# Decoder layer with a mixture of experts: gate products on rounded parts and remainders, and a new order in the expert stage

## The edit

- The gate weights are kept as a rounded part and a remainder, side by side (`wg_parts`). For each batch and half of the channels one pass multiplies the rounded x2 by both, and one multiplies the remainder of x2 by the rounded part. Remainder times remainder is left out. VectorE sums the two halves while it reads the bank.
- The first gate products stand behind the first two hidden products; the second ones stand two experts further on, and the turning of the second half one expert further on.
- ScalarE writes x2T and its rounded form pair by pair. VectorE makes both residual sums of the second half, and two of its statistics, before the first combine; the rest of the statistics, the root and the offset come earlier among the experts.
- Output layernorms of the first three pairs move from VectorE to ScalarE, with an offset made on GpSimd. The last expert writes its two batches to two banks, each with its own combine; the last store is issued by ScalarE. Two loops are written out.

```diff
--- before.py
+++ after.py
@@ -45,6 +45,7 @@
 EXPERT_BUFS = 4
 HID_BUFS = 4
 ROOT_AT = 7
+LAST_ROOT_AT = 5
 GUESS_AT = 5
 WARM = 6
 AHEAD = 2
@@ -80,6 +81,7 @@
         ffn_hi = sb("ffn_hi", [128, FFN_W], F32R)
         ffn_lo = sb("ffn_lo", [128, FFN_W], F32R)
         wg_sb = sb("wg_sb", [128, C, E])
+        wg_parts = sb("wg_parts", [128, C, 2, E], F32R)
         const_sb = sb("const_sb", [128, CONSTS])
         ident = const_sb[:, IDENT:IDENT + 128]
         block_ones = const_sb[:, BLOCK:BLOCK + 128]
@@ -114,6 +116,7 @@
         three_halves = sb("three_halves", [S, HB])
         minus_one = sb("minus_one", [S, HB])
         offset = sb("offset", [S, HB])
+        final_offset = sb("final_offset", [S, 2])
 
         vT = sb("vT", [128, B, C, S])
         skip_ctx = sb("skip_ctx", [S, B, D])
@@ -149,6 +152,7 @@
         ps_conv, ps_turn = [bank[5], *bank[0:3]], bank[6:8]
         ps_hidden, ps_expert = bank[3:5], [*bank[0:3], bank[5]]
         ps_gates = ps_expert[3], ps_turn[0]
+        ps_last = ps_expert[3], ps_turn[1]
 
 
         ld_w, ld_lora = [sem("ld_wq"), sem("ld_wk"), sem("ld_wvo")], sem("ld_lora")
@@ -156,7 +160,7 @@
             sem("ld_bqk"), sem("ld_bvo"), sem("ld_skip"), sem("ld_mask"), sem("ld_const"))
         ld_x, ld_ctx_rows, ld_ctx_cols = sem("ld_x"), sem("ld_ctx_rows"), sem("ld_ctx_cols")
         first_kM_ready = sem("first_kM_ready")
-        ld_wg, ld_ffn = sem("ld_wg"), sem("ld_ffn")
+        ld_wg, ld_ffn, wg_hi_ready, wg_lo_ready = sem("ld_wg"), sem("ld_ffn"), sem("wg_hi_ready"), sem("wg_lo_ready")
         ld_xT = [sem(f"ld_xT{i}") for i in range(XT_BUFS)]
         ld_toep = [sem(f"ld_toep{i}") for i in range(TOEP_SLOTS)]
         stored = sem("stored")
@@ -190,7 +194,7 @@
         w_hi_ready, w_lo_ready, x2T_split, h_split, skip_ready = (
             sem("w_hi_ready"), sem("w_lo_ready"), sem("x2T_split"), sem("h_split"), sem("skip_ready"))
         h_done, h_ready, expert_done, combined = sem("h_done"), sem("h_ready"), sem("expert_done"), sem("combined")
-        final_ready = sem("final_ready")
+        final_ready, last_ready, final_mean, final_at = sem("final_ready"), sem("last_ready"), sem("final_mean"), sem("final_at")
 
         def half(n):
 
@@ -239,10 +243,11 @@
                         sp.wait_ge(conv_done, NH * n + i + u - TOEP_SLOTS + 1)
                         sp.dma_start(toep_sb[:, u], toep[bass.ds(i + u, 1)].rearrange("o p k m -> (o p) k m")
                                      ).then_inc(ld_toep[u], 16)
-            with sp.Fori(0, B) as b:
+            for b in range(B - 2):
                 sp.wait_ge(final_ready, b + 1)
-                sp.dma_start(out[bass.ds(b, 1)].rearrange("o s d -> (o s) d"),
-                             final[:, bass.ds(b, 1), :].rearrange("s o d -> s (o d)")).then_inc(stored, 16)
+                sp.dma_start(out[b], final[:, b]).then_inc(stored, 16)
+            sp.wait_ge(last_ready, 1)
+            sp.dma_start(out[B - 2], final[:, B - 2]).then_inc(stored, 16)
             sp.wait_ge(stored, 16 * B)
 
 
@@ -332,6 +337,8 @@
             log_variance(B - 1, 1)
             guess_root(B - 1, 1)
             vT_out(B - 1)
+            act.wait_ge(ld_wg, 16)
+            nc.scalar.copy(wg_parts[:, :, 0], wg_sb[:]).then_inc(wg_hi_ready, 1)
             act.wait_ge(ld_ffn, 32)
             for part in range(W_PARTS // 2, W_PARTS):
                 weights_hi(part, 1)
@@ -347,12 +354,19 @@
 
             def x2T_out(n):
 
-                for t in (x2T, x2T_hi):
-                    for q in range(2):
+                for q in range(2):
+                    for t in (x2T, x2T_hi):
                         pair = 2 * n + q
                         act.wait_ge(x2T_done, pair + 1)
                         nc.scalar.copy(t[:].rearrange("p c (b s) -> p c b s", b=B)[:, :, 2 * pair:2 * pair + 2, :],
                                        ps_turn[q][:].rearrange("p (b c s) -> p c b s", b=2, c=C)).then_inc(x2T_ready, 1)
+
+            def final_norm(p):
+
+                act.wait_ge(final_at, p + 1)
+                for u in range(2):
+                    nc.scalar.activation(final[:, 2 * p + u], x2[:, 2 * p + u], ACT.Identity, bias=final_offset[:, u:u + 1],
+                                         scale=rstd[:, u:u + 1]).then_inc(final_ready, 1)
 
             def gate_exponent(n):
                 act.wait_ge(gating, GATING_OPS * n + GATE_SHIFTED)
@@ -374,26 +388,31 @@
                 relu(e, e, e < HID_BUFS)
                 if e == 1:
                     gate_exponent(0)
+            relu(E, 0)
             log_variance(B + 1, HB)
             guess_root(B + 1, HB)
-            relu(E, 0)
             relu(E + 1, 1)
+            x2_norm(1)
             relu(E + 2, 2)
-            x2_norm(1)
             relu(E + 3, 3)
+            relu(E + 4, 4)
             x2T_out(1)
-            for k in range(E + 4, E * B // 2):
+            log_variance(B + 2, 2)
+            guess_root(B + 2, 2)
+            for k in range(E + 5, E * B // 2):
                 if k % E == GUESS_AT and k > E + GUESS_AT:
                     log_variance(B + 1 + k // E, 2)
                     guess_root(B + 1 + k // E, 2)
                 relu(k, k % E)
-                if k == E + 4:
-                    log_variance(B + 2, 2)
-                    guess_root(B + 2, 2)
-                if k == E + 6:
+                if k == 2 * E:
                     gate_exponent(1)
+                if k % E == 1 and k > E + 1:
+                    final_norm(k // E - 2)
+            final_norm(B // 2 - 2)
             log_variance(B + B // 2 + 1, 2, 2)
             guess_root(B + B // 2 + 1, 2, 2)
+            act.wait_ge(last_ready, 2)
+            act.dma_start(out[B - 1], final[:, B - 1]).then_inc(stored, 16)
 
 
         @block.gpsimd
@@ -542,12 +561,15 @@
                 weights_lo(i + W_PARTS // 2, 1)
             inverse_roots(B, ROOT_ONE * B, HB)
             row_offset()
+            pool.wait_ge(wg_hi_ready, 1)
+            nc.gpsimd.tensor_tensor(wg_parts[:, :, 1], wg_sb[:], wg_parts[:, :, 0].bitcast(F32), ALU.subtract
+                                    ).then_inc(wg_lo_ready, 1)
             for u in range(CONV_BUFS):
                 products(1, NH - CONV_BUFS + u, u)
             weights_lo(W_PARTS - 1, 1)
 
             def split_x2T(pair):
-                pool.wait_ge(x2T_ready, 4 * (pair // 2) + 3 + pair % 2)
+                pool.wait_ge(x2T_ready, 2 * pair + 2)
                 at = lambda t: t[:, :, 2 * S * pair:2 * S * (pair + 1)]
                 nc.gpsimd.tensor_tensor(at(x2T_lo), at(x2T), at(x2T_hi).bitcast(F32), ALU.subtract).then_inc(x2T_split, 1)
 
@@ -566,6 +588,15 @@
                 pool.wait_ge(gating, GATING_OPS * n + 1)
                 nc.gpsimd.tensor_tensor(apart[:, half(n)].rearrange("p b (e f) -> p b e f", e=E), theirs, own, ALU.subtract
                                         ).then_inc(gate_apart, 1)
+
+            def final_offsets(p):
+
+                pool.wait_ge(newton, ROOT_ONE * B + ROOT_MANY * (p + 2))
+                if p > 0:
+                    pool.wait_ge(final_ready, 2 * p)
+                nc.gpsimd.tensor_tensor(final_offset[:], moments[:, 0:2, 0], rstd[:, 0:2], ALU.mult).then_inc(final_mean, 1)
+                pool.wait_ge(final_mean, p + 1)
+                nc.gpsimd.tensor_tensor(final_offset[:], final_offset[:], minus_one[:, 0:2], ALU.mult).then_inc(final_at, 1)
 
             split_x2T(0)
             split_x2T(1)
@@ -576,16 +607,18 @@
             split_hidden(E + 1, 1)
             split_hidden(E + 2, 2)
             split_hidden(E + 3, 3)
+            split_hidden(E + 4, 4)
             split_x2T(2)
-            split_hidden(E + 4, 4)
+            split_hidden(E + 5, 5)
             split_x2T(3)
-            for k in range(E + 5, E * B // 2):
+            for k in range(E + 6, E * B // 2):
                 split_hidden(k, k % E)
-                if k == E + 5:
+                if k == E + 7:
                     gates_apart(1)
-                if k % E == ROOT_AT:
-                    p = k // E
+                p = k // E
+                if k % E == (ROOT_AT if p < B // 2 - 1 else LAST_ROOT_AT):
                     inverse_roots(B + 1 + p, ROOT_ONE * B + ROOT_MANY * p, 2)
+                    final_offsets(p - 1)
 
 
         @block.vector
@@ -849,7 +882,8 @@
 
                 h = half(n)
                 dve.wait_ge(gate_done, n + 1)
-                issue(nc.vector.tensor_copy(gate[:, h].rearrange("p b e -> p (b e)"), ps_gates[n][:, 0:HB * E]))
+                parts = ps_gates[n][:, 0:HB * 2 * E].rearrange("p (b t e) -> p b t e", b=HB, t=2)
+                issue(nc.vector.tensor_reduce(gate[:, h], parts.rearrange("p b t e -> p b e t"), AX.X, ALU.add))
                 settled(n, 1)
                 issue(nc.vector.tensor_reduce(top[:, h], gate[:, h], AX.X, ALU.max))
                 settled(n, 2)
@@ -906,52 +940,56 @@
                         scalar=row(weight, 2 * p + u)[:, e:e + 1], in1=row(x2, 2 * p + u),
```

(89 more changed lines are left out.)

## The program it belongs to

```python
def _L0_ffn_ref(x, wg, w1, w2):
    TOP_K = 4
    B, S, D = x.shape
    xt = x.reshape(B * S, D)
    gate = xt @ wg
    top_val, top_idx = jax.lax.top_k(gate, TOP_K)
    gs = jax.nn.softmax(top_val, axis=-1)
    gs_eff = jnp.ones_like(gs) + gs - jax.lax.stop_gradient(gs)
    h = jax.nn.relu(jnp.einsum('nd,ehd->neh', xt, w1))
    out_all = jnp.einsum('neh,eoh->neo', h, w2)
    out_k = jnp.take_along_axis(out_all, top_idx[:, :, None], axis=1)
    out = jnp.einsum('nk,nko->no', gs_eff, out_k)
    return out.reshape(B, S, -1)
...
    x = _layernorm(x + _L0_ffn_ref(x, L0_ffn_wg, L0_ffn_w1, L0_ffn_w2), axis=-1)
```

## Where the time went without the edit

| | |
|---|---|
| median of 3 runs | 201.66 us (201.17 to 201.73) |
| the profiled execution | 201.88 us, span 200.1 us |
| TensorE busy | 186.3 us (93%) |
| VectorE busy | 156.2 us (78%) |
| ScalarE busy | 105.0 us (52%) |
| GpSimd busy | 121.9 us (61%) |

### Profiler output for the unedited kernel

One profiled execution on the slowest core, in us unless ns is written; L12 is line 12 of the kernel. 1 busy time (PEld: TensorE's weight loads), 2 busy tenths in 40 slices (PEclk: granted clock), 3 DMA queues, 4 the chain that ended last, 5 costly groups with the idle time before them and its releaser, 6 DMA issues.

```text
span 200.1 us, 4393 instructions
## 1 busy us (share of the span) xinstructions
PE 186.3 (93%) x1292; PEld 141.6 (71%) x1292; DVE 156.2 (78%) x366; ACT 105.0 (52%) x432; POOL 121.9 (61%) x174
## 2 busy tenths in 40 slices
PE   7999999999999999899799999899999899999940
PEld 7757667767677777566455566457998799999930
DVE  0336466778788888997996999999899588996892
ACT  2036998999999988861023000044442864454510
POOL 2023236557685859696769999996552488556520
PEclk9999999999999999999999999999999999999995
DMA  5599700040000002401122332230000000000103
GB/s 143 161 348 388 283 0 26 5 133 2 3 0 5 0 0 49 167 26 56 52 67 64 105 105 84 79 105 0 0 3 0 0 5 2 26 32 0 52 0 105
DMA packets 10805, 13.40 MB, mean 67 GB/s; under 512 B 1537, under 2 KB 9857, under 8 KB 10401
## 3 DMA queue, kind: packets, MB, share of 16 engines
q1 hardware_dynamic: 10320, 13.09, 20.2%
q10 hardware_dynamic: 464, 0.07, 0.2%
HBM read 12.10 MB, written 1.05 MB: 66 GB/s over the span
## 4 chain that ended last, share of the span: by engine, by line
PE 36%; DVE 10%; issue 3%; DVEq 1%; ACT 1%
PE bank L1078 12%; PE bank L1079 6%; PE bank L1197 5%; PE bank L1198 5%; PE bank L1199 5%; DVE x_sb L904 3%; PE bank L1175 2%; DVE stats L925 1%; ACT x_sb L345 1%; DVE x_sb L825 1%; DVE z L720 1%; PE bank L1157 1%; PE bank L1166 1%; PE bank L1057 1%; DVE x L629 1%
## 5 line engine op out<-in xcount | busy, mean ns | idle before, releaser
L272 ACT ACTIVATE probs<-bank,bound 128x128 f32<-128x128 f32 x128 | 45.6, 381 | 6.4 <-DVE bound L663 5.6
L559 POOL TENSOR_TENSOR hT_lo<-probs,hT_hi 128x256 fp32r<-128x256 f32 x32 | 23.8, 745 | 19.9 <-ACT hT_hi L369 11.5
L412 POOL TENSOR_TENSOR kM<-kT,const_sb 128x512 f32<-128x512 f32 x15 | 15.8, 1054 | 30.5 <-ACT kT L264 30.5
L1078 PE MATMUL bank<-kv,toep_sb 128*128 128x512 f32 x64 | 33.1, 598 | 1.0 <-DVE z L720 0.8
L458 POOL TENSOR_TENSOR kv<-vT,ctx_c 128x512 f32<-128x512 f32 (+1 forms) x32 | 33.5, 1072 | 0.1
L663 DVE TENSOR_REDUCE bound<-bank 128x4 f32<-128x512 f32 x32 | 20.6, 686 | 15.1 <-PE bank L1014 15.1
L904 DVE SCALAR_TENSOR_TENSOR x_sb<-bank,weight,x_sb 128x256 f32<-128x256 f32 (+1 forms) x64 | 26.9, 476 | 3.1 <-PE bank L1199 2.3
L272 ACT ACTIVATION_READ_ACCUMULATOR probs<-bank,bound 128x1 f32 x128 | 28.1, 220 | 0.0
L369 ACT ACTIVATE probs<-bank 128x256 f32<-128x256 f32 x32 | 12.2, 382 | 20.6 <-PE bank L1199 20.4
L1079 PEld LDWEIGHTS bank<-kv,toep_sb 128*128 128x128 f32 x64 | 12.2, 190 | 15.3 <-issue 15.3
L720 DVE TENSOR_TENSOR z<-bank,ctx_c 128x512 f32<-128x512 f32 x32 | 21.2, 683 | 1.7 <-PE bank L1079 1.0
(11 more groups left out here) (106 smaller groups left out, 417.3 us busy)
## 6 DMA issues: line engine op xcount, KB each, us to landing
toep_sb<-in_toep SPq DMA_DIRECT2D x32, 128.0 KB, 2.0
ffn_sb<-in_ffnT SPq DMA_DIRECT2D x2, 1024.0 KB, 9.2
xT_sb<-in_xT SPq DMA_DIRECT2D x8, 128.0 KB, 4.2
x_sb<-in_x SPq DMA_DIRECT2D x1, 1024.0 KB, 8.2
ctx_r<-in_ctx_rows SPq DMA_DIRECT2D x1, 1024.0 KB, 10.2
ctx_c<-in_ctx_cols SPq DMA_DIRECT2D x1, 1024.0 KB, 10.8
out<-x SPq DMA_DIRECT2D x8, 128.0 KB, 1.7
w_sb<-in_WT SPq DMA_DIRECT2D x2, 256.0 KB, 4.1
```

The costliest lines, as they stand in the source:

```text
L272: ins = nc.scalar.activation(probs[:, c, t, r * S:(r + 1) * S], ps_heads[c][t][:, r * S:(r + 1) * S], ACT.Exp, bias=bound[:, c, t, r:r + 1 ...
L559: nc.gpsimd.tensor_tensor(hT_lo[:, u], hT[:, u], hT_hi[:, u].bitcast(F32), ALU.subtract).then_inc(h_split, 1)
L1078: mm(ps_conv[slot][:], near, kv[:, slot], start=True, stop=False)
```

## A guess before measuring

The prediction took TensorE as all but fully busy from 138.91 us until the last expert, so work taken from it shows. Sum: 201.66 - 0.6 - 1.1 + 0.7 + 0.3 - 0.5 = about 200.5 us, between 199.1 and 201.7.

## Timing with the edit

Change in run time: -0.6%.

The changed kernel takes 199.86 us (median of 20 runs, 198.28 to 201.63) against 201.19 us for the kernel before (20 runs, 199.65 to 202.02). The ratio is 0.994, 95% interval 0.9918 to 0.9962: by the ratio 1.2 us faster, with 0.8 and 1.7 us as the bounds (the medians differ by 1.33 us). The profiled execution took 199.66 us, its span is 197.7 us (200.1 before).

What follows compares the result with a forecast made beforehand.

Steps and rivals of the forecast that it cites:

- Gate products: Sixteen instructions on TensorE, 1.7 us before, forecast at 1.4 us as single passes, twice: minus 0.6 us.
- Early statistics: TensorE's wait for hT_hi at 154.5 to 155.7 us goes, with second-half statistics three experts earlier: minus 1.1 us.
- The fifth expert waits for the first combine: First combine ends some 2 us later than 148.0; the fifth expert needs its buffer near 149.4: plus 0.7 us.
- The second gate products wait for a remainder on GpSimd: Second gate products on TensorE wait for a remainder made on GpSimd, 1.25 us each: plus 0.3 us.
- Tail: Last combine starts on its first half, two norms leave VectorE, last two stores use two queues: minus 0.5 us.
- the way to slower: Slow passes, a late first combine and extra GpSimd operations together give 202.3 us; chance of slower 0.13.
- the 0.11 us pace: In the slower case, TensorE's single gate passes keep a pitch of 0.11 us or more each.
- the late first combine: In the slower case, the first combine, 2.5 us behind, stalls TensorE for 1.5 us.
- GpSimd's extra offset operations: In the slower case, extra offset operations on GpSimd stall TensorE another 0.5 us.

## Looking back

### Why the kernel got faster, and by no more

**The main cause of the gain is in the last stores.** Before, all eight stores were issued by one loop on SyncE, in which one issue begins 0.89 us after the other; the issuing itself takes 0.34 us of that, and the trace doesn't show what the rest goes to. The rows of the last two pairs were all normalized within 1.6 us, so four stores queued up, and the last was issued 1.31 us after its row was ready. In the changed kernel the third pair's stores are issued at 189.8 and 190.3 us instead of 195.3 and 196.2, the loop is written out, and ScalarE issues the last store: 0.03 us after its row. The time from the last normalized row to the end fell from 3.41 to 2.18 us. With the loop written out and the last store on ScalarE, and nothing else changed in the kernel before, the time was 0.9937 of it (0.9914 to 0.9961), as much as the whole change gave (0.994, 0.9918 to 0.9962). With the loop put back into the changed kernel, that piece took 2.85 us again.

**The expert stage gave nothing on balance**: 53.35 us before and 53.45 after, from the first product behind the last convolution to the end of the last expert product. Inside it a gain and a loss cancel. The early statistics of the second half, alone on the kernel before, cut it to 51.53 us and the kernel to 0.988 (0.9845 to 0.9914), which is more than the whole change gave. The later place of the second half (its turning one expert later, its gate products two) takes back 1.2 us: 52.79 us, against 51.57 us with the old place, both with full-precision gate products. The single-pass gate products take another 0.66 us (53.45 against 52.79 us). Each of these lengths is read from one trace; two traces of the same expert stage gave 53.35 and 53.37 us.

The prediction gave 200.5 us from a base of 201.66, that is 1.2 us faster; measured is 1.2 us faster. Its total came out right by luck, as most of its terms were not:

1. *Gate products, minus 0.6 us.* Wrong: nothing. Sixteen single passes take 1.70 us and the sixteen full-precision instructions 1.71 us. The prediction named both cases, a pace of 0.11 us set by the weight load or half of that, and took the middle; the pace is 0.11 us. It doesn't follow the moving columns: the turning instructions behind the first gate products have 128 of them and stand 0.11 us apart as well (eight from 141.16 to 142.01 us). Each has a weight load of its own, of 128 columns. Trainium skill, "TensorE: Matmul & The Clock Gate", section "LDWEIGHTS (loading the stationary operand)", gives columns / 1.2 ns for a weight load, an estimate of 107 ns for 128 columns; the measured 0.11 us agrees for full float32 and for the rounded type. No run loaded fewer columns, so that the load sets the pace is argued and not shown.
2. *Early statistics, minus 1.1 us.* Right in mechanism, too small: alone they cut the stretch by 1.8 us. The wait of TensorE at 154.3 to 155.7 us was 1.27 us by the distance between starts, two products behind it cost 0.1 us more than usual each, and the eight instructions that turn the second half took 1.17 us instead of 0.79.
3. *The fifth expert waits for the first combine (VectorE adding an expert's output to x2, which frees its bank), plus 0.7 us.* Wrong: it doesn't wait. The first combine was forecast 2 us later. Counted from the start of the stretch it came 1.26 us later: the gates were read 1.24 us later, and the chain from there to the combine took 5.96 us, 5.94 before, although one more pair of residual sums and two statistics now stand in it. All four residual sums took 1.40 us without a break, where VectorE had stood idle for 0.68 us ahead of its first two. The combine ends at 148.16 us, 0.6 us before the fifth expert's first product at 148.78.
4. *The second gate products wait for a remainder on GpSimd, plus 0.3 us.* Right, and too small: 0.51 us.
5. *Missed altogether: what late gate weights do afterwards.* The second half's gate products stand two experts later, so its weights end at 172.9 us; the first combine of the third pair and the statistics of the second pair queue up behind them on VectorE. ScalarE stands 2.1 us before its logarithm, its relu comes late, and TensorE waits 0.45 us, with slow products behind. It is the same wait that the early statistics had removed, for the next pair. With the old place ScalarE stands there for 0.2 us, and the wait is gone. This wait is 0.69 us of the 1.2 us; the rest is small hold-ups of TensorE between 157 and 169 us, whose cause stays open.
6. *Tail, minus 0.5 us.* Right in direction, and mis-sized: 1.41 us. The last combine, which begins on half an expert, gave 0.14 us. The two norms taken out from between statistics and root gave about 0.05 us: before, they had filled time in which VectorE waits for ScalarE, and with them put back the piece was no longer (3.93 us against 4.23). The stores gave 1.23 us; the prediction saw two queues and didn't read the loop period, which the trace of the kernel before showed (four issues in 3.00 us).

Of the way to slower that it named, the 0.11 us pace came true; the late first combine stalled nothing; and GpSimd's extra offset operations cost about 0.1 us, not 0.5: the wait near the end is 0.44 us with them and 0.33 us with the norms back on VectorE, 0.31 us in the kernel before.

So an overestimate in the experts (forecast -0.7 us, measured +0.1) met an underestimate of the tail (-0.5 against -1.4).

The output layernorms on ScalarE and GpSimd cost or give next to nothing in the stretch: 51.57 us with them and the second half at its old place, beside 51.53 us without them; and 54.19 beside 54.23 us in two traces of the changed kernel's expert stage with the same fall of the clock. Open: how much it is in the changed kernel at full clock. Stores and early statistics alone were not put together in one kernel, nor was the written-out loop tried with the last store left on SyncE.

### What to carry to other kernels

Look at the issuing engine behind the last result: a loop of stores has a period of its own (0.89 us here, 0.4 us between two written-out issues), and if several results become ready at once, it is added to the end. When a chain of small operations is moved later to fill a gap, follow its last result to the next place where it is needed; the wait that early statistics had removed came back one pair later. A product with 8 or 16 moving columns cost 0.11 us here in either precision; other passes save time only if there are fewer of them. A total that comes out right proves no term of the sum: read the pieces.

### What the runs showed of the hardware

- A rounded operand doesn't make a short product cheaper: 0.11 us for each rounded pass with 8 or 16 moving columns, and for each of the two instructions of a full float32 product with 8. With 256 columns a rounded pass takes 0.12 us.
- After a wait, the first pass of TensorE with 256 columns runs 0.22 to 0.23 us before the next starts, instead of 0.12. It is 0.20 us without any wait, too, where such a pass follows the short gate or turning products. Several short waits cost more than their idle time shows.
- TensorE's granted clock fell amid full work in two of the eight traces. In the changed kernel with its stores back in the loop it was 0.60 over these 4.2 us, and for most of them products started 0.21 us apart instead of 0.12, the level of 1.2 GHz in place of 2.4:

```profile
166.50:170.70 4.20, 4.20 (x24) 4.20 (x24) 2.31 (x7) 0.95 (x4) 2.42 (x8) 0.60 0.00 0
```

Seventeen products take 3.53 us instead of 2.0: about 1.5 us. The other trace is that of the changed kernel with its output layernorms back on VectorE (0.53 over 3.6 us). In both the engine had before that waited 0.5 us and then done the second gate products in single passes, and the clock fell within the next five products. The changed kernel did the same in its profile and kept 1.00; the five kernels with full-precision second gate products kept it as well. Whether the single passes bring it about was not tried. A row of the clock in a stretch must be read before two stretches are compared.
